# Source one-hots of the weighing from broadcast lane rows, one-hots of its tail on two engines, and one record copied ahead in the placing

### Which function is being tuned?

```python
q = (x @ Wq.T + bq).reshape(N, H, D)        # k and v alike; H = 8, D = 16
scores = jnp.sum(q[src] * k[dest], axis=-1) / jnp.sqrt(jnp.float32(D)) + attention_mask
ex = jnp.exp(scores - segment_max(scores, src)[src])
weights = ex / segment_sum(ex, src)[src]
weighted = v[src] * weights[:, :, None]
out = segment_sum(weighted, dest, num_segments=N).reshape(N, F) @ Wo.T + bo
```

### What was edited?

*Placing.* The record of the next group's first tile is copied ahead of this group's last scatter, and the wait for `row_idx` stands ahead of a group's first scatter only.

```diff
+                    if j == 0:
+                        wait_count(pool, s_sent[b], 16 * PG * i)
                     pool.tensor_copy(out[:, b, j, :], e.rec[:, bass.ds(g * PG + j, 1), :].rearrange("p t r -> p (t r)")
                                     ).then_inc(s_rec, 1)
 
                 def send(i, b):
                     g = 2 * i + b
-                    wait_count(pool, s_sent[b], 16 * PG * i)
-                    record(g, b, 0)
-                    pool.wait_ge(s_idx, g + 1)
                     for j in range(PG):
-                        if j + 1 < PG:
-                            record(g, b, j + 1)
+                        ahead, half, there = (i, b, True) if j + 1 < PG else pair_at(i, b, 1)
+                        if there:
+                            record(2 * ahead + half, half, (j + 1) % PG, ahead)
                         pool.wait_ge(s_rec, PG * g + j + 1)
+                        if j == 0:
+                            pool.wait_ge(s_idx, g + 1)
```

```diff
                 def front(g, r):
-                    wait_count(dve, s_tr, g - 1)
-                    lane_onehot(dve, c, g * G, G, oh[:, r % 2]).then_inc(s_oh, 1)
+                    dve.wait_ge(s_lr[r % 2], (g - r) * 8 + 16 * (r // 2 + 1))
+                    wait_count(dve, s_v, g - 1)
+                    dve.tensor_scalar(oht[:, r % 2].rearrange("p k n -> p (k n)"), lane_rows[:, r % 2, :], c.pid[:, 0:1],
+                                      None, ALU.is_equal).then_inc(s_oht, 1)
...
-                def turned(g, r):
-                    act.wait_ge(s_tr, g + 1)
-                    if r == RING - 1 and group_at(g, r, 1)[2]:
-                        weights(g + 1)
-                    wait_count(act, s_v, g - 1)
-                    act.activation(oht[:, r % 2].rearrange("p k n -> p (k n)"), pst[:, 0:G * P],
-                                   ACT.Copy).then_inc(s_oht, 1)
+                def lane_row(g, r):
+                    wait_count(act, s_oht, g - 1)
+                    act.dma_start(lane_rows[:, r % 2, :], lanes_of(c, g * G, G)).then_inc(s_lr[r % 2], 16)
...
-                    for by, work in ((0, turned), (-1, lanes)):
+                    for by, work in ((2, lane_row), (1, weights), (-1, lanes)):
...
-                    for by, work in ((1, turn), (0, values)):
+                    for by, work in ((2, turn_weights), (0, values)):
```

```diff
+                def last_onehots(d, r):
+                    dve.wait_ge(s_din[r], (d - r) * (16 // RING) + 16)
+                    dve.wait_ge(s_dsum, 2 * d)
+                    dve.scalar_tensor_tensor(out=doh[1].rearrange("p (k n) -> p k n", k=G),
+                                             in0=c.iota[:, :].unsqueeze(1).to_broadcast([P, G, P]), scalar=-1.0,
+                                             in1=drows[:, r, G:DT, DL].unsqueeze(2).to_broadcast([P, G, P]),
+                                             op0=ALU.mult, op1=ALU.is_equal).then_inc(s_doh[1], 1)
...
-                    for by, work in ((-1, weighed), (2, front), (3, divide), (4, inverse)):
+                    for by, work in ((-1, weighed), (1, front), (3, divide), (4, inverse)):
                         at, slot, there = group_at(g, r, by)
                         if there:
                             work(at, slot)
+                    if isinstance(d, int) and TAIL <= d < DTOT:
+                        last_onehots(d, r)
...
-                    for h in range(2):
-                        wait_count(act, s_doh, 2 * d + h - 1)
+                    halves = 1 if isinstance(d, int) and d >= TAIL else 2
+                    for h in range(halves):
+                        wait_count(act, s_doh[h], d)
```

More of the change, by code:

```diff
@@ L691, in send @@
                             out[:, b, j, :], None, bounds_check=SLOTS - 1, oob_is_err=False).then_inc(s_sent[b], 16)
+                record(0, 0, 0, 0)
                 each_pair(pool, send)
@@ L1387, in lane_onehots @@
                                                  bias=drows[:, r, h * G + k, DL:DL + 1])
-                        ins.then_inc(s_dsq, 1)
-                    for h in range(2):
-                        act.wait_ge(s_dsq, 2 * d + h + 1)
+                        ins.then_inc(s_dsq[h], 1)
+                    for h in range(halves):
+                        act.wait_ge(s_dsq[h], d + 1)
                         wait_count(act, s_dsum, 2 * d + h - 1)
-                        act.activation(doh[h][:, :], dsq[:, h, :], ACT.Relu, bias=1.0, scale=-1.0).then_inc(s_doh, 1)
+                        act.activation(doh[h][:, :], dsq[:, h, :], ACT.Relu, bias=1.0, scale=-1.0).then_inc(s_doh[h], 1)
                 def step(g, r, d):
-                    for by, work in ((0, turned), (-1, lanes)):
+                    for by, work in ((2, lane_row), (1, weights), (-1, lanes)):
                         at, slot, there = group_at(g, r, by)
@@ L1449, in step @@
                         block_sums(behind(d, 1), (r - 1) % RING)
-                each_weighing(pe, step, lead=1, lag=1)
+                each_weighing(pe, step, lead=2, lag=1)
 BW = 4
```

52 lines of the change are left out of this document (23 added, 29 removed).

### What does the profiler show before the change?

One profiled execution on the slowest core, in us unless ns is written; L12 is line 12 of the kernel. 1 busy time (PEld: TensorE's weight loads), 2 busy tenths in 40 slices (PEclk: granted clock), 3 DMA queues, 4 the chain that ended last, 5 costly groups with the idle time before them and its releaser, 6 DMA issues. The chain is left out here.

```text
span 5269.8 us, 92538 instructions
## 1 busy us (share of the span) xinstructions
PE 3144.0 (60%) x23217; PEld 2620.2 (50%) x23218; DVE 2710.9 (51%) x7267; ACT 1162.6 (22%) x2974; POOL 3658.7 (69%) x5014
## 2 busy tenths in 40 slices
PE   6544444444356666666245547777765577777776
PEld 5433333333244444444134436666664467666775
DVE  7655555555354444444742225556556544444445
ACT  0111111110000000000011116666674222222222
POOL 1688888888688888888257776556532577777773
PEclk9766565665676666766555557778787899999998
DMA  2222222221322222222011114444452233333333
GB/s 88 82 71 78 73 79 72 73 78 45 102 70 68 70 69 70 70 70 69 17 36 53 53 61 130 118 121 131 125 131 79 72 76 77 77 77 77 77 77 80
DMA packets 332380, 414.38 MB, mean 79 GB/s; under 512 B 65472, under 2 KB 248698, under 8 KB 331289
## 3 DMA queue, kind: packets, MB, share of 16 engines
q1 hardware_dynamic: 224120, 235.21, 14.8%
q0 software_dynamic: 108192, 178.36, 13.0%
HBM read 258.34 MB, written 155.00 MB: 78 GB/s over the span
## 5 line engine op out<-in xcount | busy, mean ns | idle before, releaser
L1306 POOL DMA_INDIRECT dst_rows_dram<-we_rows,we_idx x832 | 806.7, 970 | 549.3 <-issue 404.7
L1838 POOL DMA_INDIRECT ed_bg<-b_rows_dram,ed_idx x832 | 808.9, 972 | 262.4 <-issue 244.7
L937 POOL DMA_INDIRECT vals<-k_rows_dram,sc_idx x832 | 831.2, 999 | 148.7 <-POOL sc_idx L926 133.8
L689 POOL DMA_INDIRECT records_dram<-rec_out,row_idx x784 | 785.9, 1002 | 209.2 <-POOL rec_out L676 165.0
L1054 PE MATMUL ps_q<-tab 128*128 x1664 | 376.9, 418 | 417.6 <-DVE tab L950 417.4
L1054 PEld LDWEIGHTS ps_q<-tab 128*128 128x128 f32 x1664 | 349.2, 319 | 445.1 <-issue 445.1
L1872 DVE TENSOR_TENSOR vals<-vals,ps_ed_s 128x128 f32 x832 | 239.0, 287 | 389.7 <-PE ps_ed_s L1969 299.6
L982 DVE TENSOR_TENSOR vals<-ps_q,vals 128x1024 f32<-128x1024 f32 x104 | 127.4, 1225 | 600.9 <-DMA vals<-k_rows_dram,sc_idx 600.9
L1351 DVE TENSOR_TENSOR vals<-vals,ps_block_sums 128x128 f32 x1072 | 307.0, 286 | 217.5 <-PE ps_block_sums L1439 60.0
L1429 PE MATMUL ps_v<-value_tab,tab 128*128 x1664 | 373.5, 395 | 73.3 <-issue 71.8
L1948 PE MATMUL ps_z<-ident,ed_bg 128*128 128x128 f32 x832 | 243.7, 293 | 243.7 <-DMA ed_bg<-b_rows_dram,ed_idx 243.1
(11 more groups left out here) (366 smaller groups left out, 7827.6 us busy)
## 6 DMA issues: line engine op xcount, KB each, us to landing
dst_rows_dram<-zero_rows SPq DMA_DIRECT2D x94, 753.0 KB
we_dst_rows<-dst_rows_dram SPq DMA_DIRECT2D x134, 528.0 KB
tab<-lanes_dram SPq DMA_DIRECT2D x104, 256.0 KB, 3.4
ed_lane_rows<-lanes_dram SPq DMA_DIRECT2D x104, 256.0 KB
vals<-k_rows_dram,sc_idx POOLq DMA_INDIRECT x832, 2.6
dst_rows_dram<-we_rows,we_idx POOLq DMA_INDIRECT x832, 2.3
ed_bg<-b_rows_dram,ed_idx POOLq DMA_INDIRECT x832
records_dram<-rec_out,row_idx POOLq DMA_INDIRECT x784
```

What stands on the lines that cost most here:

```text
L689: pool.indirect_dma_start(c.rec_rows, bass.IndirectOffsetOnAxis(ap=idx[:, b, j:j + 1], axis=0), out[:, b, j, :], None, bounds_check=SLOTS ...
L937: pool.indirect_dma_start(kg[:, r, k * F:(k + 1) * F], None, c.k_dram[:, :], bass.IndirectOffsetOnAxis(ap=idx[:, r, k, C_DST:C_DST + 1], a ...
L1306: pool.indirect_dma_start(c.d_dram[:, :], bass.IndirectOffsetOnAxis(ap=idx[:, r, k:k + 1], axis=0), rows[:, r, k, :], None).then_inc(s_sen ...
L1838: pool.indirect_dma_start(bg[:, r, k * F:(k + 1) * F], None, c.b_dram[:, :], bass.IndirectOffsetOnAxis(ap=idx[:, r, k:k + 1], axis=0)).the ...
```

### How long did it take before?

| what | value |
|---|---|
| median of three executions | 5291.77 us |
| the profiled execution | 5271.54 us |
| its span | 5269.8 us |
| GpSimd busy | 3658.7 us, 69% of the span |
| TensorE busy (matmuls) | 3144.0 us, 60% |
| VectorE busy | 2710.9 us, 51% |
| ScalarE busy | 1162.6 us, 22% |
| mean granted clock of TensorE | 0.737 of full speed |

### Faster or slower?

Run time went down by 2.9%.

The changed kernel takes 5134.8 us (median of 4 runs, 5132.95 to 5136.89), the kernel before 5293.5 us beside it (4 runs, 5274.97 to 5295.59). The ratio is 0.971, with a 95% interval of 0.969 to 0.973. The forecast was 5135 us. That the two agree to 1 us is luck: four of its terms were off, by +14, +2, -26 and +10 us, which cancel, and the 10 us that it added for the scale of the medians met 9 us that came from stages in which the change touches nothing.

The account below looks back on a forecast made before the run. GpSimd bounds placing and weighing alone, a ring of waits the weighing with block sums, VectorE the tail. -61 + 1 - 130 + 43 = -147 us from 5271.5 gives 5125, put at 5135 between two scales; range 5085 to 5230 (0.6).

Parts of the forecast that it names:

- saved 0.63 us on 97 borders: Placing: each border between groups shrinks from 3.31 to 2.68 us, -61 us in all.
- the remainder of 0.65 us per group: Placing: time per group from copies and scatters that VectorE delays; might double or vanish, +-0.35 us per group.
- rival A: Weighing: new one-hot falls across one scatter's start per group, +39 us and +11 us, about 5185 us; chance 0.13.
- the ring: Weighing with block sums: ScalarE's Relus and one-hot copy and TensorE's work wait in a circle; cutting it saves 130 us.
- I take 5.4 us, since neighbours so close disturb each other: Weighing with block sums: step falls from 6.56 to 5.4 us, four engines between 4.3 and 5.5; bounds 5.2 and 5.9.
- VectorE's floor of 5.2: Weighing with block sums: VectorE's own work of about 5.2 us per step, the lower bound of the new step.
- a sign that I had named as proving me wrong: Weighing: lane rows showing as the releaser of VectorE, that is VectorE waiting for their load.
- rival E: Weighing with block sums: lane rows come late, landing about 12.5 us, step 7.0 us, 5314 us in all; chance 0.03.
- The line of waits: Tail: VectorE's one-hot waits for sums that wait for its last add; steps 5.7 to 6.7 us instead of 4.15.
- rival C: Tail: doesn't grow, because TensorE finishes its second half while VectorE still adds; 5092 us; chance 0.07.
- the choice of 6.3 us: Tail: step taken between 5.7 us (high clock) and 6.7 us (low clock), +43 us over 20 steps.
- The rule against the change: Weighing's one-hot: a tensor_scalar can take the port pair shared with GpSimd, a tensor_tensor can't; loss as in rival A.

Follow-up runs that it names:

- e4: The kernel before with only the source one-hots from lane rows, placing and tail as before: 5127.3 us.
- e8: The changed kernel with six more matmuls of 512 columns per tail step on TensorE, result unused: 5125.2 us.
- e7: The kernel of e1 with one of the four scatters of each weighing group left out: 4952.7 us, one run.
- e1: The changed kernel with the tail undone, ScalarE writing both halves of the destination one-hots to the end: 5084.3 us, ratio 0.962.
- e2: The changed kernel with VectorE's tail one-hots put behind the adds of their step: 5090.7 us.
- e5: The kernel of e1 with the weighing's source one-hots written by a tensor_tensor, not a tensor_scalar: 5100.6 us.
- e9: The kernel of e1 with VectorE doing `keep` ahead of `nodes` in placing: 5071.6 us, ratio 0.960.

### Why was the prediction right where it was, and wrong where it was?

**Placing, -47 instead of -61.** The step "saved 0.63 us on 97 borders" held: without the hold-ups the stage is 60.3 us shorter. The term that was mis-sized is the remainder of 0.65 us per group, which I took as unchanged ("this may double or vanish") without asking which operations make it. The records show them for 0.45 us of it, (21.5 + 22.9) / 98: operations of VectorE, nearly all with two inputs in SBUF, that lie across a start. Some 0.14 us more comes from every fourteenth group, which takes 13.7 us instead of 11.9, in the kernel after 13.3 instead of 11.4; why is open. With the border gone, the first scatter behind row_idx starts earlier in VectorE's burst, the one-hot L233 holds 48 instead of 34 scatters, and for 0.44 instead of 0.31 us. The bound of +-0.35 us per group did cover it. The earlier trace rows showed the scatter 0.13 us ahead of row_idx; more rows of VectorE behind it would have shown what the next one meets.

**Weighing alone, +3 instead of +1.** The longest scatter takes 1.22 us, none 1.3; rival A, at 5185 us, is out. The new one-hot does hold scatters in this part, but few: 976 ns on average against 967 in the earlier trace rows, about 3 us over 384 scatters.

**Weighing with block sums, -156 instead of -130.** The change did what was forecast: the ring is cut, e4 alone gives the whole gain, and ScalarE is no longer awaited by TensorE's values. What is not shown is how much of it is the ring and how much the clock. The kernel before, with its ring, also has steps of 5.08 to 5.5 us where the clock is high (0.93 from 3600 to 3640); no run raised its clock without cutting the ring, as e8 does for the tail, so that rival stands. The step that was mis-sized is "I take 5.4 us, since neighbours so close disturb each other". It is 5.16, below even my bound of 5.2. Two things were wrong in it. I had counted TensorE's 24 matmuls at the low clock (5.1 us) as one of four close neighbours; the granted clock rose to 0.94, so that TensorE needs 3 x 1.16 = 3.5 us and was no neighbour at all. And VectorE's floor of 5.2 had been read from the earlier trace rows at 5.19; in e7, where GpSimd has slack, it runs at 5.14. ScalarE's issue of the load, estimated at 0.37, takes 0.34 us. The lane rows were late twice, a sign that I had named as proving me wrong, in the waits of 3124 to 3702:

```profile
DVE tab L1338 <- DMA tab<-lanes_dram: 11.5, 2, 10.5
```

The wait of 10.5 us stands at the entry into this part: ScalarE waits 13.5 us for the first rows of the block sums, and the lane rows of a later group are asked for only behind its Relu. GpSimd had scatters in store and kept its pitch of 1.27 us through it, so it cost nothing; the other, 1.0 us, is at 3403. No other wait for them shows in this part, so rival E's slow step did not come, but the room that the prediction gave them, a landing of 9 us, holds only away from the borders of the parts.

**Tail, +53 instead of +43.** The line of waits is as forecast, link by link, and e1 and e2 show that the wait and not the work costs it (rival C is out). The loss lies 1 us beyond the upper bound of 52. The mis-sized term is the choice of 6.3 us between 5.7 (high clock) and 6.7 (low clock): the clock was at the lower level all through (0.52, 2.00 us for eight matmuls), so the low end was the one to take, and the earlier trace rows had said so with the 0.51 of the weighing alone. Both ends were sized well: 6.73 us in most steps at the low clock, and 5.82 in most steps of e8 with the clock up.

**The rule against the change.** I had weighed the exchange of a tensor_tensor for a tensor_scalar as a possible loss. It is one, and a small one: in the kernel before 24 scatters of the weighing start inside the old one-hot (L733) and are too long by 2.3 us in all, in the kernel after 103 start inside the new one (L1338), by 9.7 us. Rival A had the direction right and the size wrong. But it isn't the kind of the operation that makes the difference: e5, with a tensor_tensor in the new one's place, has 153 scatters held by 32.7 us, and for both kinds a held scatter waits until about 0.13 us before the end. The Trainium skill, "SBUF — State Buffer", section "Who interferes with whom", also says that an instruction of VectorE with two inputs in SBUF contends with one of GpSimd that reads SBUF. The trace agrees for GpSimd's copies. The same section infers that a tensor_tensor doesn't hold up a DMA's descriptor generation, as that needs the write side; for these indirect DMAs, which read their indices from SBUF, the measurement differs: 0.44 us in 48 scatters, and the measurement decides. I had read the half of that section that speaks of modes, and not the half on two inputs.

**The sum.** On the profiled scale -137 us against -147, so the terms' errors (+14, +2, -26, +10) cancelled, and 9 us came from stages the change doesn't touch. Of those, 7 are hold-ups in the last stage. In the scoring stage (+4.7 us, with -1.9 in the softmax behind it) the hold-ups fell a little, and the median gather rose from 0.958 to 0.967 us, in every kernel that has placing's new `send` and in none without it. Why is open. The median of before lies 22 us above its profiled execution, which the choice "between the two scales" took up by half; the kernel after has no such spread (4 us), since its second part stays at the high clock, where the profile of before has steps of both kinds (5.08 to 5.5 us and 6.4 to 7.15).

**The best version.** e9 (placing and source one-hots as changed, tail undone, `keep` ahead of `nodes`) at 5071.6 us beats the changed kernel by 63 us and the one before by 208. They weren't measured side by side; their ratios to the kernel before are 0.960 (0.958 to 0.963) for e9, 0.962 (0.959 to 0.965) for e1 and 0.971 (0.969 to 0.973) for the changed kernel. Both beat it clearly, but the ratios don't tell e9 and e1 apart. e1 alone, one line away from the changed kernel, has 50 of the 63.

### What carries over to other kernels?

Moving work to the engine that has time for it pays nothing if the operation's wait is put ahead of work that others wait for: place it by what it waits for, behind the work that is ready (e2), and check first whether the engine that is relieved was the limit at all (e1). If a ring of waits is cut, or one is made, count the clock as a result of it: here eight matmuls took 1.16 us, instead of up to 2.05, where the ring was cut, and 2.00 us where the new wait made TensorE stand. And where GpSimd sets the pace, list which VectorE operations with two SBUF inputs, and which casts and tensor_scalars, lie across its starts, all of them and not only the one that is moved; the sum of their remainders is the price.

### What did the runs show of the hardware?

- An indirect DMA or a copy of GpSimd that starts while a VectorE operation with two inputs in SBUF runs is held until about 0.13 us before that operation ends (0.58 us left: 0.44 us longer, 48 scatters; 0.41 left: 0.28, 48 scatters). Taken off, the placing stage of the ten kernels with the new `send` stands within 2.1 us (1069.0 to 1071.1), and the last stage of all twelve kernels within 0.1 us (1045.2 to 1045.3), where their times differ by 7.5 us. Why 0.13 us and not zero is open, and so is what sets how two loops fall against each other.
- A tensor_scalar has the same effect in the scoring stage of before: 78 gathers that start with 0.48 us of L950 left are 0.35 us longer on average. A cast with one input in SBUF has it too (e9: 25 scatters, 0.21 us left, 0.08 us longer). In e5 the two kinds could be compared in one place, and the shorter operation won.
- A kernel's time can change by some us in stages whose code is the same, through these hold-ups alone. With ranges of 4 us between the runs of one kernel that looks like a real effect of an edit, and has to be looked up in the stage.
- Matmuls whose result nobody uses made a stage faster (e8: the tail 136.0 us instead of 147.6): with six more in each step, in TensorE's idle time, the granted clock rose from 0.50, the lower level, to 0.93, mostly the higher.
